# Scan output and gating by channel instead of by token, with the norm folded into the output projection

## What was changed

The scan's output is made with channels on partitions (two tensors of 128 channels by 512 tokens). The weights of a matmul are now x, with 64 columns, and what moves is the decay-weighted B-C product. The part from earlier states runs in 64 by 64 quarters of the array on C that was multiplied by the decay beforehand; for that the decays' exponentials are made in rows, stored, and broadcast back by DMA. The Gelu branch is made by channel too. The gate is two multiplications, its output goes straight into the projection, and is turned back (8 transposes) only for the norm's statistics. The mean is taken out by centered output weights, the scale 1/std is applied in the residual, and the norm's bias becomes a row that is added to x on GpSimd. PReLU is the maximum of y and alpha*y (with signs flipped where alpha is over 1): one ScalarE and one VectorE instruction in place of three on ScalarE and one on GpSimd. The convolution's bias is added by one matmul for two chunks.

```diff
 gelu_in:
-                for i in range(2):
-                    c = 2 * j + i
-                    last = products(pe, ps_u[:, i * DI:(i + 1) * DI],
-                                    [h[:, PAD + c * P:PAD + (c + 1) * P] for h in g.h[q]], [w[:, :] for w in g.w2],
-                                    start=True, stop=True)
-                last.then_inc(u2_done, 1)
+                products(pe, ps_u[:, :], [w[:, j * P:(j + 1) * P] for w in g.w2], [h[:, PAD:PAD + L] for h in g.h[q]],
+                         start=True, stop=True).then_inc(u2_done, 1)
 conv_x:
-                wait(pe, xc_read, 2 * f + c // 2)
-                pe.matmul(out, g.ones_r[:, :], g.xbias[0][:, :], start=True, stop=False)
-                pe.matmul(out, g.ones_r[:, :], g.xbias[1][:, :], start=False, stop=False)
+                if i == 0:
+                    wait(pe, xc_ready, 2 * f + c // 2)
+                    pe.matmul(ps_x[:, :], g.ones_r[:, :], g.bias_rows[:, :, :].rearrange("p i d -> p (i d)"),
+                              start=True, stop=False)
 scan (TensorE):
-                wait(pe, *((hn_ready, 2 * b) if c < 2 else (hh_ready, 4 * b + c - 1)))
+                if c == 0:
+                    wait(pe, var_ready, b)
                 if c == 1:
                     pe.wait_ge(first_state, b + 1)
+                    pe.wait_ge(c_dec_ready, b + 1)
...
-                    pe.matmul(ps[:, DI:2 * DI], swapped[q][0:DS, c * P:(c + 1) * P], state[:, c, :], start=True, stop=True)
+                    for i in range(2):
+                        for j in range(2):
+                            rows = slice(j * HALF, (j + 1) * HALF)
+                            pe.matmul(ps_y[j][i * HALF:(i + 1) * HALF, cols], state[rows, c, i, :],
+                                      c_dec[rows, c - 1, i, :], start=True, stop=False)
...
                 for h in range(NH):
-                    last = pe.matmul(ps[:, h * HD:(h + 1) * HD], wts[c % 2][:, h, :],
-                                     xc[q][:, c, h * HD:(h + 1) * HD], start=True, stop=True)
+                    j, i = h // 2, h % 2
+                    last = pe.matmul(ps_y[j][i * HALF:(i + 1) * HALF, cols], xc[q][:, c, h * HD:(h + 1) * HD],
+                                     wts[c % 2][:, h, :], start=(c == 0), stop=True)
 new_state:
-                pe.matmul(ps_g[0:DS, 0:DI], b_tok[q][:, c, :], xd[:, c, :], start=True, stop=True).then_inc(st_done, 1)
+                for j in range(2):
+                    last = pe.matmul(ps_g[j * HALF:(j + 1) * HALF, ST0:ST0 + P], b_tok[q][:, c, :],
+                                     xd[:, c, j * P:(j + 1) * P], start=True, stop=True)
 transposes (normed_t before, turn_back after; same place in TensorE's order, between conv_x 2 and conv_x 3):
-                for c in range(NC):
-                    pe.wait_ge(z_ready, 4 * b + c + 1)
+                pe.wait_ge(hh_ready, 2 * b + 2)
+                for c in range(NC):
                     for j in range(2):
-                        last = pe.transpose(ps_y[j][:, c * P:(c + 1) * P], z[:, c, j * P:(j + 1) * P], g.ident[:, :])
+                        at0 = (c % 2) * DI + j * P
+                        last = pe.transpose(ps_y[c // 2][:, at0:at0 + P], hh_t[:, j, c * P:(c + 1) * P], g.ident[:, :])
 VectorE:
+            def prelu_x(f, r, q, j):
+                dve.wait_ge(xc_slope, 2 * f + j + 1)
+                dve.tensor_tensor(xc[q][:, 2 * j:2 * j + 2, :], ps_x[:, :].rearrange("p (c d) -> p c d", c=2),
+                                  x_sloped[:, :, :], ALU.max).then_inc(xc_ready, 1)
+            def decay_c(b, r, q):
+                dve.tensor_tensor(c_dec[:, :, :, :],
+                                  bc(c_both[q][:, P:L].rearrange("p (c l) -> p c l", c=NC - 1), 2, 2),
+                                  ecs[q][:, :, :, :], ALU.mult).then_inc(c_dec_ready, 1)
 carry_state:
-                own("b", dve_b, dve.tensor_tensor(carried, state[:, c], bc(dec_all[0:DS, c, :], 2, HD), ALU.mult))
-                dve.tensor_tensor(state[:, c + 1, :], ps_g[0:DS, 0:DI], carried[:, :], ALU.add).then_inc(next_state, 1)
+                for i in range(2):
+                    last = dve.scalar_tensor_tensor(state[:, c + 1, i, :], state[:, c, i, :], dec_all[:, c, i:i + 1],
+                                                    ps_g[:, ST0 + i * HD:ST0 + (i + 1) * HD], ALU.mult, ALU.add)
 gate_y (for each of 4 chunks before: yv, yy, hh, bn_stats; after, once, when all four are done):
+                dve.wait_ge(y_done, 4 * b + 4)
+                for j in range(2):
+                    dve.tensor_tensor(hh_t[:, j, :], ps_y[j][:, :], u2_t[q][:, j, :], ALU.mult).then_inc(hh_ready, 1)
 norm:
-                for c in range(NC):
-                    dve.tensor_scalar(z[:, c, :], hh[:, c, :], mv[:, c, 0:1], rstd[:, c:c + 1], ALU.subtract,
-                                      ALU.mult).then_inc(z_ready, 1)
+                dve.wait_ge(turned, b + 1)
+                for c in range(NC):
+                    last = dve.bn_stats(stat[:, c, :], ps_y[c // 2][:, (c % 2) * DI:(c % 2 + 1) * DI])
+                own("b", dve_b, last, apart=True)
+                own("b", dve_b, aggregate(stat, mv))
+                dve.tensor_scalar(var[:, :], mv[:, :, 1], EPS, None, ALU.add).then_inc(var_ready, 1)
 residual:
-                dve.tensor_tensor(x1_of(b), ps_u[:, :], xr[q][:, :], ALU.add).then_inc(x1_ready, 1)
+                for c in range(NC):
+                    s = slice(c * D, (c + 1) * D)
+                    last = dve.scalar_tensor_tensor(x1[:, s], ps_u[:, s], rstd[:, c:c + 1], xr[q][:, s], ALU.mult, ALU.add)
 VectorE's order in a step:
                 norm2_stats_and_place(t[0], *s, has(b, -1), has(b, -2))
-                    gate_y(b, r, q, 0)
                     carry_state(b, r, q, 1)
                     weights(b, r, q, 2)
-                    gate_y(b, r, q, 1)
                     carry_state(b, r, q, 2)
                     weights(b, r, q, 3)
-                    gate_y(b, r, q, 2)
+                    prelu_x(*f, 0)
                     dt_in(*a)
-                    gate_y(b, r, q, 3)
+                    gate_y(b, r, q)
                     norm1_stats(*n)
                     norm(b, r, q)
                     norm1_moments(*n)
                     prelu_bc(*f)
                     decay_args(*f)
                 softplus_and_choose(a[0], t[0], has(b, 2), has(b, -1))
+                    prelu_x(*f, 1)
 GpSimd: add_prelu (twice a step) gone, and new:
+                pool.tensor_tensor(x, x, bc(mb[q][:, MB_AB], 1, NC), ALU.add).then_inc(xr_ready, 1)
```

More of the change, by code:

```diff
@@ L54 @@
 DT_MAX = 20.0
-MODW = 4 * D
-MB_GA, MB_SB, MB_CB, MB_GB = (slice(n * D, (n + 1) * D) for n in range(4))
-MIXW = 3 * D
+MODW = 5 * D
+MB_GA, MB_AB, MB_SB, MB_CB, MB_GB = (slice(n * D, (n + 1) * D) for n in range(5))
+MIXW = 4 * D
+HALF = P // 2
+LO_ROW = 32
 def wait(eng, sem, value):
@@ L225, in _ @@
             sp.dma_start(g.alpha[:, :], g.prelu_a.partition_broadcast(P)).then_inc(loaded, 16)
-            sp.dma_start(xbias[:, :], g.conv_b[0:DI].rearrange("(o c) -> o c", o=1)).then_inc(loaded, 16)
+            for row in (0, LO_ROW):
+                sp.dma_start(xbias[row:row + 1, :], g.conv_b[0:DI].rearrange("(o c) -> o c", o=1)).then_inc(loaded, 16)
             sp.dma_start(g.bcbias[:, :], g.conv_b[DI:CH].rearrange("(p o) -> p o", o=1)).then_inc(loaded, 16)
@@ L324, in _ @@
             pe.matmul(g.psum[3][:, 0:NB], wmod_sb[:, D:2 * D], sc[:, :], start=True, stop=True)\
-                .then_inc(col_done, 1)
+                .then_inc(mod_done, 1)
             pe.wait_ge(wbx_loaded, 16)
             for j in range(NJ):
+                if j == NJ - 1:
+                    pe.wait_ge(made, 7)
+                    pe.wait_ge(w3_gained, 1)
+                    for i in range(2):
+                        pe.matmul(g.psum[2][:, P:P + D], mean_of[:, :], w3_gain[:, i, :], start=(i == 0), stop=(i == 1))
+                    for i in range(2):
+                        last = pe.matmul(g.psum[3][0:NB, P:P + D], ln_bias[:, i, :], g.w3_sb[:, i, :], start=(i == 0),
+                                         stop=(i == 1))
+                    last.then_inc(w3_summed, 1)
                 pe.wait_ge(cw_loaded[j], 16)
@@ L375, in _ @@
             step(dve.tensor_copy(rows[:, MB_SB], mod[:, 3 * D:4 * D]))
-            dve.tensor_scalar(rows[:, MB_CB], mod[:, 4 * D:5 * D], 1.0, None, ALU.add).then_inc(rows_done, 1)
+            step(dve.tensor_scalar(rows[:, MB_CB], mod[:, 4 * D:5 * D], 1.0, None, ALU.add))
+            dve.wait_ge(loaded, 16 * N_SMALL)
+            step(dve.tensor_scalar(g.flip[:, :], g.alpha[:, :], 1.0, 2.0, ALU.is_le, ALU.mult))
+            dve.tensor_scalar(g.flip[:, :], g.flip[:, :], -1.0, None, ALU.add).then_inc(flip_ready, 1)
@@ new lines, in _ @@
+            dve.wait_ge(flip_ready, 1)
+            step(dve.tensor_scalar(g.bcbias[:, :], g.bcbias[:, :], g.flip[:, 0:1], None, ALU.mult))
```

(101 more changed lines are left out.)

178 lines of the change are left out of this document (94 added, 84 removed).

## What the kernel has to compute

```python
h = _layernorm(x) * (1 + ca) + sa
zxbcdt = u @ W_in1.T                                   # u is h here
A_t = softplus(dt) * A[None, None, :]
conv = conv1d(xBC, conv_w, causal, width 4) + conv_b[None, :, None]      # 384 channels to 384
conv = jnp.maximum(conv, 0) + prelu_a * jnp.minimum(conv, 0)
# the scan: 4 chunks of 128 tokens, 4 heads of 64 channels, 64 states
Y_diag = jnp.einsum('bcln,bcsn,bhcls,bcshp->bclhp', C, B, Lmat, X)
states = jnp.einsum('bcln,bhcl,bclhp->bchpn', B, decay_states, X)
new_states = jnp.einsum('bhzc,bchpn->bzhpn', decay_chunk, states)
Y_off = jnp.einsum('bcln,bchpn,bhcl->bclhp', C, states_off, state_decay_out)
out = (Y_diag + Y_off).reshape(b, Lseq, D_INNER)       # 256 channels
u2 = jax.nn.gelu(u @ W_in2.T, approximate=False)
h = u2 * out
hn = (h - mu) / jnp.sqrt(var + LN_EPS) * ln_g + ln_b   # over the 256 channels
x = x + ga * (hn @ W_in3.T)
h = _layernorm(x) * (1 + cb) + sb                      # the experts' input and the router's
```

## Baseline

| | |
|---|---|
| time, median of 3 runs (lowest to highest) | 805.61 us (803.81 to 811.86) |
| the profiled execution: its time, its span | 807.43 us, 805.6 us |
| busy share of the span: TensorE, its weight loads | 85%, 72% |
| busy share of the span: VectorE, ScalarE, GpSimd | 78%, 70%, 65% |
| busy in the 100 us from 300 us on: TensorE, VectorE, ScalarE, GpSimd | 96.62, 86.42, 79.66, 71.76 us |
| granted clock in the same 100 us | 0.98 |

### One profiled run, no edit

The page is one execution under the profiler, slowest core; times in us unless marked ns, Lnnn a source line. Parts: engine busy times, 40 slices in busy tenths (PEclk is TensorE's granted clock), DMA queues, the critical chain, the costliest instruction groups (busy, mean ns, idle before and its releaser), DMA issues. The chain is left out here.

```text
span 805.6 us, 19125 instructions
## 1 busy us (share of the span) xinstructions
PE 682.4 (85%) x4834; PEld 576.6 (72%) x4834; DVE 624.5 (78%) x2191; ACT 563.1 (70%) x1349; POOL 519.9 (65%) x549
## 2 busy tenths in 40 slices
PE   6889999999999999999999998524999999999200
PEld 3777778877778777777877776414999999989200
DVE  3347798789889879979988786543899898888287
ACT  3597887787878877877888775223888888878100
POOL 2233557777777767767787676471777777767463
PEclk9699999999999999999999996556999999999755
DMA  5222132232322322322232324034677777776397
GB/s 185 88 85 79 54 106 74 79 112 71 98 92 70 102 85 71 101 84 73 89 103 55 93 90 90 28 93 124 183 204 203 199 203 204 195 182 186 95 329 234
DMA packets 95790, 98.47 MB, mean 122 GB/s; under 512 B 10561, under 2 KB 77506, under 8 KB 93682
## 3 DMA queue, kind: packets, MB, share of 16 engines
q1 hardware_dynamic: 76850, 72.10, 32.6%
q0 software_dynamic: 8768, 18.24, 6.5%
q10 hardware_dynamic: 10112, 7.49, 2.9%
HBM read 69.93 MB, written 23.66 MB: 116 GB/s over the span
## 5 line engine op out<-in xcount | busy, mean ns | idle before, releaser
L1594 POOL DMA_INDIRECT pair_out<-yb,target x144 | 144.6, 1004 | 61.6 <-issue 44.4
L678 POOL DMA_INDIRECT lists<-ext,pos x128 | 134.0, 1047 | 35.2 <-issue 34.9
L620 POOL TENSOR_TENSOR rstd<-var,neg_half 128x4 f32<-128x4 f32 x47 | 55.1, 1172 | 81.0 <-DVE var L1254 29.0
L88 PE MATMUL bank<-hs_hi,w_up_hi 128*128 128x256 f32 x288 | 88.2, 306 | 0.5
L997 PEld LDWEIGHTS bank<-xc,wts 128*128 128x128 f32 x512 | 65.8, 201 | 22.9 <-issue 20.3
L773 ACT ACTIVATE seg<-csb,cs 128x128 f32<-128x128 f32 x256 | 81.3, 393 | 1.4 <-DMA csb<-cs_rows 1.4
L90 PE MATMUL bank<-hs_hi,w_up_lo 128*128 128x256 f32 x288 | 81.7, 284 | 0.0
L89 PE MATMUL bank<-hs_lo,w_up_hi 128*128 128x256 f32 x288 | 81.6, 283 | 0.0
L88 PE MATMUL bank<-tap_x_hi,h_hi 128*128 128x256 f32 x256 | 79.9, 312 | 0.0
L997 PE MATMUL bank<-xc,wts 128*128 128x64 f32 x512 | 74.6, 291 | 5.5 <-DVE wts L1221 3.9
L1669 PE MATMUL bank<-wo_sb,act_t 128*128 128x128 f32 x576 | 76.8, 276 | 2.8 <-DVE act_t L1713 2.7
(11 more groups left out here) (254 smaller groups left out, 2099.3 us busy)
## 6 DMA issues: line engine op xcount, KB each, us to landing
w1b<-w SPq DMA_DIRECT2D x72, 258.0 KB
csb<-cs_rows SPq DMA_DIRECT2D x16, 1024.0 KB
xb<-lists SPq DMA_DIRECT2D x72, 132.0 KB
y<-pair_out SPq DMA_DIRECT2D x32, 256.0 KB, 5.4
xa<-u SPq DMA_DIRECT2D x16, 256.0 KB
xr<-u SPq DMA_DIRECT2D x16, 256.0 KB, 2.9
swapped<-bc_t SPq DMA_DIRECT2D x32, 128.0 KB, 2.3
out<-res ACTq DMA_DIRECT2D x16, 256.0 KB, 5.2
```

The costliest lines, as they stand in the source:

```text
L88: pe.matmul(out, left_hi, right_hi, start=start, stop=False)
L620: pool.tensor_tensor(dst[:, :], src[:, :], g.neg_half[:, :], ALU.pow).then_inc(done, 1)
L678: pool.indirect_dma_start(out=g.lists, out_offset=bass.IndirectOffsetOnAxis(ap=pos[q][:, k, c:c + 1], axis=0), in_=ext[:, c, :], in_offset ...
L1594: pool.indirect_dma_start(out=g.pair_out, out_offset=bass.IndirectOffsetOnAxis(ap=target[q][:, s:s + 1], axis=0), in_=yb[q][:, s, :], in_o ...
```

## Measured

Run time went up by 0.69%.

| | before | after |
|---|---|---|
| time, median of 14 runs each (lowest to highest) | 811.38 us (803.81 to 821.20) | 815.02 us (813.55 to 820.96) |
| ratio to the kernel before, 95% interval | | 1.0069 (1.0045 to 1.0093) |
| the profiled execution: its time, its span | 807.43 us, 805.6 us | 814.19 us, 812.3 us |

A forecast was written before the change was run, and what follows sets the result against it. TensorE bounded the mixer before, VectorE's chain almost as long; after, legs of 14.4 and 13.9 us make a 28.3 us step, 0.6 us less. That saves 10 us, setup takes 2 back: 798 us, range 776 to 814.

The forecast's parts named there:

- TensorE gets 3 to 5 us a step shorter: Mixer step on TensorE: state and head products in array halves and quarters, with merged bias matmuls, save 3 to 5 us.
- VectorE has some 5 us less: Mixer step on VectorE: losing z, carried product and chunk scaling and adding, less what it gains, saves some 5 us.
- Little of this sets the end: Mixer step: lighter engines hardly shorten it; two legs set it, and TensorE will idle some 3 us waiting for VectorE.
- From the last chunk to the selection 13.9 us, where it was 12.2: Second leg of the mixer step: statistics wait for gate, convolution pieces and 8 transposes, making it 13.9 us, 12.2 before.
- The second norm's chain keeps its length: First leg of the mixer step: decay_c and split residual offset the chain's gains; last chunk ends no earlier than 14.4 us.
- A step takes 28.9 us before: Mixer loop before the change: one step, read between two router rank matmuls, takes 28.9 us and runs 16 times.
- The strongest way to the other side: Mixer: decay_c and split residual push the second norm 1.5 us later; step 29.8 us, kernel 820; slower by over 1%: 0.20.
- the 2 us for setup: Setup, outside the mixer's steps: the change costs 2 us there, taken back from the 10 us gain.

## Looking back

### Why the prediction was wrong: a transfer that was not on the path before

The forecast was 798 us with 776 to 814, and faster more likely than anything else. Measured was 815.02 us and a ratio of 1.0069 (1.0045 to 1.0093) to the kernel before: slower.

The main cause of the measured outcome: the mixer is set by a loop of waits through all engines, once a step, and not by the work of any. The loop is read in two legs: from the end of the router's selection on VectorE to the end of the last scan chunk on TensorE, and from there to the next selection. The change took work from every engine (per 400 us of the mixer TensorE is busy 327 us for 384, VectorE 277 for 341), but made the second leg longer by 1.8 us a step and let the first get shorter by only 1.0. The second leg is longer (13.84 us for 12.06) because the norm's statistics now wait for gate, convolution piece and 8 transposes: with the transposes one convolution piece earlier, and nothing else changed, the kernel took 790.18 us (ratio to the kernel before 0.9761), and that leg 12.20 us. The first leg could have been 2.8 us shorter and was not, because a new DMA load ends in it: with the store and the load of the decays' exponentials moved ahead in the DMA queue, and nothing else changed, the kernel took 791.44 us (0.9772), and that leg 14.94 us instead of 16.71. With both it took 765.18 us (0.9456).

Point by point:

- *TensorE gets 3 to 5 us a step shorter.* Right. Its busy time is 384.24/400 of a 29.81 us step before, 28.6 us, and 327.22/400 of 30.54 us after, 25.0: 3.6 us less. A chunk's product with the state went from 0.70 to 0.45 us and the head products from 1.10 to 0.66.
- *VectorE has some 5 us less.* Near: by the same sum, 25.4 us before and 21.1 after, 4.3 us less.
- *Little of this sets the end; TensorE will idle some 3 us a step waiting for VectorE.* Right in kind, too small in size: from 200 to 500 us it waits 4.1 us a step for VectorE, 2.1 of them for B and C, 1.4 for decay_c and 0.6 for the scan's weights.
- *From the last chunk to the selection 13.9 us, where it was 12.2.* Right: 13.84 in the mean of eleven steps.
- *The second norm's chain keeps its length, because decay_c and the split residual delay it by what else it gains, so that the last chunk ends 14.4 us after the selection (14.5 as counted here, from the end of the selection itself).* This is the step that failed, and no row stood behind it. The chunk ended after 16.71 us. The variance of the second norm came 8.60 us after the selection, not some 6.7 as that sum needs. I had priced decay_c, the product of C and the decays' exponentials, by its own duration, which is indeed 0.96 us, and not by its input: it waits for a load that starts only after a store, which stands in a queue behind copies that wait for VectorE. Decay_c started 5.9 us after the selection; with the store moved it started after 4.2, the variance came after 6.92 and the leg was 14.94 us long. In the six of its eleven steps in which TensorE ran at a granted clock of 1.00 behind the selection it was 14.5 us, the leg as I had reckoned it; in the other five (0.58 to 0.71) it was 15.5.
- *A step takes 28.9 us before.* This was off too, and hid in the sum. The one step that I had read was like seven of eleven; the mean was 29.81, as four took 30.2 to 32.4 us. So the forecast of 28.3 us a step would have meant 24 us less over 16 steps (an estimate from that mean), and not the 10 us that it claimed. Without the load's wait the step was 28.80 us and the kernel 791 us, 7 us under my figure. That 815 us lies only 1 us above the range is luck: the step after was 2.2 us longer than forecast, and the step before 0.9 us longer than I had read. Against 28.9 us a step, 30.54 would have made the kernel some 26 us slower (1.64 us in 16 steps, an estimate).
- *The strongest way to the other side: the second norm comes 1.5 us later than estimated, a step of 29.8 us, 820 us.* (With the 2 us for setup that the forecast counts, 822.) The norm did come later, by 2.0 us, and the step took 30.54 us, but not for the reason given: I took the delay for a matter of VectorE's work, and it was a DMA. The range ended at 814 us, below this rival's own figure. Slower by over 1% had a chance of 0.20, within 1%, where 0.7% slower falls, 0.33. The new chain of two DMAs was part of the change as described: the exponentials are stored and broadcast back.

What was not foreseen at all did little in this kernel: TensorE's granted clock fell to half after its new idle time. With the projection put ahead of the transposes of B the mean clock was lower still (0.89 for 0.93), and the step was the same (30.56 us for 30.54). It costs time once the waits that hide it are gone: with the store and the transposes both moved, the seven steps with a lower clock behind the selection took 1.0 us more than the four at full clock.

### What to carry to other kernels

Where an in-order pipeline's engines are all coupled in each step, find the loop of waits that closes on itself, cut it in legs at one mark, and price a change by what it does to each leg; work taken off engines beside the loop is worth nothing, even off the busiest. A slow stretch that a longer wait hides comes back when that wait is removed, so gains measured one by one need not add up. A new operand on such a loop costs the time at which its data land, so follow it back through store, queue position and load, and place its store where its data are ready, ahead of transfers that wait for others. Take the length of a step from the mean of many, not from the pair of rows at hand.

### What the runs showed of the hardware

- Eight instructions on 64 by 64 quarters of the array with 128 columns took 0.45 us a chunk, where two on 64 rows of the array with 256 columns took 0.70; eight with 64 weight columns and 128 moving ones took 0.66 us, where eight with 128 and 64 took 1.10. So twice the moving columns took less time. The Trainium skill, TensorEngine Tiling (Array Packing), Key Properties, says that different tiles can load weights and multiply in parallel; no run here tells such overlap from the shorter load of narrower weights.
- A store to memory and a load that depends on it took 8.0 us from the store's issue (347.20 us) to the start of the instruction that waited (355.23). The Trainium skill, DMA: Bandwidth & Descriptors (Latency and other measured facts), puts a DMA's fixed cost at about 2 us; the 3.1 us from the issue of the store to that of the load, for 8 KB, are more than that, and the measured figure is the one to go by here.
- A pause in which TensorE was busy 1.18 of 3.3 us was followed by 9 us at a granted clock of 0.50. In the kernel before, the clock was also at 0.55 from 146 to 149 us, though TensorE had been busy without a pause from 137 us on; what lowered it there stays open.
- In the kernel before, two of eleven steps took over 32 us, where seven took 28.9 or less. In three of the four long steps, all of them between 200 and 500 us, VectorE's first instruction behind the selection came late, 7.6 us in all, and nothing that the profile shows ended the wait. In two of them, the two over 32 us, the granted clock then fell to 0.56 and 0.50 for 3 us; in the third, of 31.0 us, it stayed at 1.00. In its timeline one of the waits is:

```profile
283.65 0.75 DVE L1213 TENSOR_TENSOR gm<-bank,tri 128x256 f32<-128x256 f32 x2 [2.44 <-issue]
```

What it is stays open; the kernel after has no such wait before that operation in the same stretch.
